# VectorE's scans, adds and per-job work laid out as one sequence per period

**Profile.** One profiled execution on the slowest core, in us unless ns is written; L12 is line 12 of the kernel. 1 busy time (PEld: TensorE's weight loads), 2 busy tenths in 40 slices (PEclk: granted clock), 3 DMA queues, 4 the chain that ended last, 5 costly groups with the idle time before them and its releaser, 6 DMA issues.

```text
span 3064.6 us, 48566 instructions
## 1 busy us (share of the span) xinstructions
PE 2777.9 (91%) x17480; PEld 1632.1 (53%) x17480; DVE 2777.4 (91%) x3280; ACT 1865.1 (61%) x3226; POOL 1208.1 (39%) x1157
## 2 busy tenths in 40 slices
PE   4987667999999999999999999999999998976599
PEld 2443324555555555655555565555555555544377
DVE  8559999999999999999999999999999999999833
ACT  6654536575766767585766767576766755353354
POOL 4325555353635444363535345364535520000000
PEclk9999998999999999999999999999999999999899
DMA  5977878989898998989899998989899997965521
GB/s 157 315 192 198 225 214 228 286 248 305 241 297 246 293 278 254 292 241 313 243 288 264 280 275 251 295 244 307 250 277 271 271 283 223 270 172 170 187 97 67
DMA packets 417583, 751.36 MB, mean 245 GB/s; under 512 B 41664, under 2 KB 281792, under 8 KB 417344
## 3 DMA queue, kind: packets, MB, share of 16 engines
q1 hardware_dynamic: 391920, 681.39, 77.4%
q10 hardware_dynamic: 25424, 66.86, 5.5%
HBM read 520.83 MB, written 227.28 MB: 244 GB/s over the span
## 4 chain that ended last, share of the span: by engine, by line
PE 29%; issue 26%; DVE 20%; POOL 17%; DMA 5%; ACT 2%; SPq 1%; POOLq 0%; DVEq 0%; ACTq 0%
PE ps_o L598 8%; PE ps_c L586 7%; PE ps_g L565 6%; POOL ln_x L926 5%; PE ps_x L565 4%; DVE hs L1118 4%; POOL lt L921 3%; DMA xg<-in_x_dram 3%; POOL ln_x L928 3%; POOL lt L922 3%; DVE hs L1081 3%; DVE hs L1100 2%; DVE slot L1120 2%; DVE slot L1081 2%; PE ps_x L559 2%
## 5 line engine op out<-in xcount | busy, mean ns | idle before, releaser
L586 PE MATMUL ps_c<-cb,wc 128*32 128x380 f32 (+1 forms) x9216 | 833.9, 498 | 24.2 <-ACT slot L734 17.5
L921 POOL TENSOR_SCALAR lt<-mv 128x3 f32<-128x3 f32 x192 | 214.4, 1117 | 1272.5 <-DVE mv L1063 1272.5
L598 PE MATMUL ps_o<-w_out_sb,sg 128*128 128x256 f32 x2016 | 550.4, 405 | 0.0
L565 PE MATMUL ps_g<-xt_g,w_in_sb 128*128 128x384 f32 x1440 | 511.4, 498 | 19.0 <-ACT xt_g L772 17.6
L586 PEld LDWEIGHTS ps_c<-cb,wc 128*32 128x32 f32 x9216 | 267.6, 111 | 475.9 <-issue 436.0
L565 PE MATMUL ps_x<-xt_x,w_in_sb 128*128 128x384 f32 x1424 | 505.9, 498 | 0.0
L598 PEld LDWEIGHTS ps_o<-w_out_sb,sg 128*128 128x128 f32 x2016 | 439.6, 258 | 72.4 <-issue 30.4
L797 ACT ACTIVATE ps_g<-ps_g,more 128x384 f32<-128x384 f32 x336 | 172.5, 552 | 380.5 <-PE ps_g L565 380.5
L565 PEld LDWEIGHTS ps_g<-xt_g,w_in_sb 128*128 128x128 f32 x1440 | 259.6, 189 | 262.4 <-issue 93.5
L772 ACT ACTIVATE xt_g<-ps_g,cols 128x384 f32<-128x384 f32 x336 | 206.7, 666 | 301.9 <-PE ps_g L559 301.4
L565 PEld LDWEIGHTS ps_x<-xt_x,w_in_sb 128*128 128x128 f32 x1424 | 257.8, 190 | 240.7 <-issue 96.7
(11 more groups left out here) (117 smaller groups left out, 4064.3 us busy)
## 6 DMA issues: line engine op xcount, KB each, us to landing
cb<-xin_scratch SPq DMA_DIRECT2D x768, 192.0 KB, 5.4
tab<-ratio_scratch SPq DMA_DIRECT2D x384, 384.0 KB, 5.1
xg<-in_x_dram SPq DMA_DIRECT2D x183, 384.0 KB, 6.2
xa<-in_x_dram SPq DMA_DIRECT2D x180, 384.0 KB, 5.1
xin_scratch<-xs SPq DMA_DIRECT2D x178, 384.0 KB, 5.8
scan_scratch<-slot SPq DMA_DIRECT2D x84, 768.0 KB, 7.9
sg<-scan_scratch SPq DMA_DIRECT2D x168, 384.0 KB, 4.3
out_dram<-xg ACTq DMA_DIRECT2D x168, 384.0 KB, 5.0
```

The lines of the kernel that those rows point to most:

```text
L565: ins = pe.matmul(ps_t[:, j, 0:JOB], w_in_sb[:, k, first + j * P:first + (j + 1) * P], src[:, k, :], start=(k == 0), stop=(k == KH - 1))
L586: ins = pe.matmul(acc[b][WIDE * g:WIDE * (g + 1), :, lo:hi], wc[:, j, g, dw + 1, b, :], cb[e][:, g, :, lo + dw:hi + dw], start=(dw == 0), ...
L598: ins = pe.matmul(o, parts[k].rearrange("c (p i) -> c i p", i=TILES)[:, t, :], w_out_sb[:, k, :], start=False, stop=(k == KH - 1))
L921: pool.tensor_scalar(lt[:, 0, :], mv[:, :, 1], 1.0, LN_EPS, ALU.mult, ALU.add).then_inc(ln_step, 1)
```

**Timings so far.**

| | us |
|---|---|
| median of 3 runs | 3064.63 (3063.11 to 3065.91) |
| profiled execution | 3066.35 |
| its span | 3064.6 |
| TensorE busy | 2777.9 (91%) |
| VectorE busy | 2777.4 (91%) |
| ScalarE busy | 1865.1 (61%) |
| GpSimd busy | 1208.1 (39%) |
| reset of the scan state at the end of periods 1 to 15, first and last | 502.8 and 2895.3 |

**Computes.**

```python
h = (x - mu) * rsqrt(var + LN_EPS) * ln_g + ln_b
x_in, gate = split(h @ w_in + b_in, 2)
gate = sigmoid(gate)
u = silu(conv3x3_depthwise(x_in, conv_w) + conv_b)
def ssm_scan(s):                       # a = clip(sigmoid(a_logit)), p = max(a**t, POW_MIN)
    return cumsum(s * ssm_b / p) * p * ssm_c + s * ssm_d
def bid(s):
    return 0.5 * (ssm_scan(s) + flip(ssm_scan(flip(s))))
y = 0.5 * (bid(u by rows) + bid(u by columns))
out = x + (y * gate) @ w_out + b_out
```

**Patch.** The loop over 12 jobs, each with two scan pairs and the job's work at fixed places, becomes a loop over the 24 pairs. Every pair does its forward scan, backward scan and two adds in that order. Two tables say at which of a pair's four places (before the forward scan, before the backward scan, before the first add, before the second) the residual of a job goes, and its gate product with the statistics behind it. The order of scans and adds among themselves is as before, and no instruction is added or removed.

```diff
@@ -1129,6 +1129,11 @@
                 dve.tensor_copy(state[:, 0:1], hs[:, L // 2 - 1:L // 2]).then_inc(state_saved, 1)
                 dve.tensor_copy(state[:, 1:2], hs[:, L // 2:L // 2 + 1]).then_inc(state_saved, 1)
 
+            RESIDUAL_AT = {(1, 0): 0, (3, 0): 1, (5, 0): 2, (7, 1): 3, (9, 1): 4, (11, 1): 5, (13, 2): 6, (15, 1): 7,
+                           (17, 0): 8, (18, 3): 9, (20, 3): 10, (22, 3): 11}
+            GATE_AT = {(1, 3): 0, (4, 0): 1, (6, 0): 2, (8, 0): 3, (10, 1): 4, (12, 1): 5, (14, 1): 6, (16, 0): 7,
+                       (17, 3): 8, (19, 2): 9, (21, 2): 10, (23, 3): 11}
+
             def period(n, par, x=False, conv=False, scan=False, gate=False):
                 static = isinstance(n, int)
                 if static and n == 0:
@@ -1148,28 +1153,30 @@
                     dve.scalar_tensor_tensor(out=sg[:, :, :], in0=ps_g[:, :, 0:JOB], scalar=1.0, in1=sg[:, :, :],
                                              op0=ALU.add, op1=ALU.mult).then_inc(y_done, 1)
 
-                def pair_scans(s, k):
+                def pair_scans(s, k, scans):
 
                     q = s // STEPS
                     phase, c = q // 2, HALF * (q % 2) + 2 * (s % STEPS) + k
                     src = ucf if phase == 0 else slotf[par]
-                    if c == HALF and q == 1:
+                    if c == HALF and q == 1 and 0 in scans:
 
                         settle_states(n)
                         dve.wait_ge(state_saved, 2 * n + 2)
                         add(n, par, 0, c - 1)
                         add(n, par, 0, PER_UNIT - c)
                         dve.wait_ge(d_added, (n + 1) * PER_UNIT)
-                    if c == 0 and q == 2:
+                    if c == 0 and q == 2 and 0 in scans:
                         dve.wait_ge(scan_f, before(n * (2 * PER_UNIT) + PER_UNIT))
                         dve.wait_ge(scan_b, n * (2 * PER_UNIT) + (PER_UNIT + 2))
                         add(n, par, 1, PER_UNIT - 1)
                         add(n, par, 1, 0)
                         dve.wait_ge(cols_added, (n + 1) * PER_UNIT)
-                    forward(n, src, phase, c)
-                    backward(n, src, phase, c)
-
-                def pair_adds(s, k, scans=(0, 1)):
+                    if 0 in scans:
+                        forward(n, src, phase, c)
+                    else:
+                        backward(n, src, phase, c)
+
+                def pair_adds(s, k, scans):
 
                     q = s // STEPS
                     phase, c = q // 2, HALF * (q % 2) + 2 * (s % STEPS) + k
@@ -1187,26 +1194,29 @@
                         dve.wait_ge(scan_b, pr + 3)
                         add(n, par, qq, PER_UNIT - c)
 
-                def step(s, e):
-                    gx, gg = x_job(n, s), g_job(n, s)
-                    if scan:
-                        if s == 0:
-
-                            dve.wait_ge(ucol_ready, (n + 1) * PER_UNIT)
-                        pair_scans(s, 0)
-                    if gate and scan and not (static and n == 2 and s == 0):
-                        add_residual(gg - 1, (s - 1) % 3)
-                    if scan:
-                        pair_adds(s, 0)
-                        pair_scans(s, 1)
-                    if gate:
-                        gate_values(gg)
-                    if x and has_x(n, s, 2):
-                        stats(gx + 2, e, pair_of(x_job, n, s, e) + 1)
-                    if scan:
-                        pair_adds(s, 1)
-
-                run_steps(step)
+                def job_work(i, r):
+
+                    s = RESIDUAL_AT.get((i, r))
+                    if s is not None and gate and scan and not (static and n == 2 and s == 0):
+                        add_residual(g_job(n, s) - 1, (s - 1) % 3)
+                    s = GATE_AT.get((i, r))
+                    if s is not None and gate:
+                        gate_values(g_job(n, s))
+                    s = GATE_AT.get((i, r))
+                    if s is not None and x and has_x(n, s, 2):
+                        stats(x_job(n, s) + 2, s % 2, pair_of(x_job, n, s, s % 2) + 1)
+
+                if scan:
+                    dve.wait_ge(ucol_ready, (n + 1) * PER_UNIT)
+                    for i in range(2 * PER_UNIT):
+                        job_work(i, 0)
+                        pair_scans(i // 2, i % 2, (0,))
+                        job_work(i, 1)
+                        pair_scans(i // 2, i % 2, (1,))
+                        job_work(i, 2)
+                        pair_adds(i // 2, i % 2, (0,))
+                        job_work(i, 3)
+                        pair_adds(i // 2, i % 2, (1,))
                 if scan:
                     dve.wait_ge(scan_f, before(n * (2 * PER_UNIT) + 2 * PER_UNIT))
                     dve.wait_ge(scan_b, n * (2 * PER_UNIT) + (2 * PER_UNIT + 2))
```

**Effect.** The kernel needs nearly the same time, 0.19% less.

The changed kernel took 3059.38 us (median of 20 runs, 3055.47 to 3066.21) against 3065.7 us for the kernel before in as many runs: a ratio of 0.9981, 95% interval 0.9974 to 0.9988. It is faster by 0.19%, about 6 us. The profiled execution has a span of 3056.4 us against 3064.6 us.

What follows compares the result with a forecast made beforehand. VectorE's work, tied with TensorE's, was taken to fill the period. Of its 54.8 us of waits, 12 and 8 us would stay and about 34 us go, giving 3031 us, between 3015 and 3052 us.

Steps and rivals of the forecast that it cites:

- the forecast 34 us: In the periods, VectorE's 54.8 us of waits ahead of gate products, less 12 and 8 us that stay, is about 34 us saved.
- The engines are tied: In the periods TensorE and VectorE are tied: four short jobs took 56.37 us, TensorE busy throughout and VectorE 54.16 us.
- some 20 us stay: Ahead of gate products, about 12 us of VectorE's 54.8 us of waits stay in last jobs and some 8 us elsewhere.
- Its two terms: Last job's wait of 1.01 us over 12 full periods, about 12 us; sum's reload at period starts and small misfits, some 8.
- What VectorE does fills the period: In the periods only VectorE's waits shorten the end, so at most its 54.8 us can go.
- The way to the other side: Tables and sums queued behind the output projection come late: 0.4 us in 168 jobs, 67 us, some 3098 us; slower 0.06.
- the unlikely rival: Late ratio tables and reloaded sums behind the output projection add 67 us against 34 us saved; chance of slower 0.06.
- TensorE's waits shrink with VectorE's: Ahead of the output projection, TensorE's 93.4 us of waits shrink along with VectorE's; no size given.
- Prologue and tail keep their times: The prologue, the periods without input or output side and the tail were to take the same time as before.

**Why the prediction was wrong.**

The kernel gained 6 us and not the forecast 34 us because VectorE's forward scans now wait for their tables of scan ratios: 39.4 us of such waits, 31.6 of them at two of the 24 pairs of a period (10 and 14, counted from 0), where SyncE now issues the table too late. The change took 45 us of waiting away from the gate product (54.8 to 9.8 us) and brought 38 us of it back ahead of forward scans (1.6 to 39.4 us). With the table reloads sent to a spare buffer and no scan waiting for a fresh one (the scans then read old ratios, and the scanned values are wrong), the changed kernel took 3030.27 us, while the kernel before with the same edit stayed at 3065.17 us; the difference, 34.9 us, is what the sequence is worth without that wait.

- *The engines are tied, and each waits for the other in turn.* Right. Without table waits TensorE was busy in all of seven jobs and VectorE in over 99% of them.
- *Of VectorE's 54.8 us of gate waits some 20 us stay, 12 of them in the last job and 8 at the sum's reload and at small misfits, and 34 us go.* The total held where no scan waits for a fresh table: 22.1 us stayed, and the gain was 34.9 us. Its two terms missed in opposite directions, 15.5 us in the last job and 6.6 us elsewhere, of which the sum's reload was 0.4; and the four runs of that kernel span 11 us, so that the gain agrees to 1 us is in part luck. In the changed kernel as it is, these sizes could not show: a scan that waits for its table makes the next gate product late, so the tanh is ready by then. With the even table loads alone put earlier the tanh wait was back at 20.3 us, from 8.8.
- *What VectorE does fills the period, so the sum is 54.8 - 12 - 8 and has no further term.* This is the step that failed. No term stood for the tables, though moving gate products against the scans also moves SyncE's queue against them. Before, in the period looked at, pair 14's table went out 0.03 us after its slot came free and had 9.9 us until its scan. After, it goes out 2.6 us late, with 7.1 us of work from the slot's release to the scan, so that 4.5 us are left for a load that took 6.1 us. The scan then waits 1.6 us, 20.3 us at this pair over all periods, and 11.3 us more at pair 10.
- *The way to the other side: tables and sums issued behind the output projection come late, 0.4 us in each of 168 jobs, 67 us.* The mechanism was there for the tables, at 39.4 us; for the sums it was not (0.7 us). The waits are few and long, 29 in all, 20 of them at two pairs of a period, not one in each job. It was priced as the unlikely rival when it belonged in the sum as a cost.
- *TensorE's waits shrink with VectorE's.* Wrong as things were: ahead of the output projection 93.4 us became 91.1 us. A scan held up by its table holds up the gate product behind it; without table waits TensorE's wait there was 74.6 us.
- *Prologue and tail keep their times.* Right: the reset of the scan state at the end of period 1 came at 502.4 us (502.8 before), and from the last reset to the end it was 170.0 us (169.3).

At pairs 10 and 14 the issuing order made the tables late, and not the traffic: with only the even table load moved ahead of the sum's load in SyncE's program, the same bytes, the waits there went from 31.6 us to nothing and the time to 3043.84 us (ratio to the kernel before 0.9933, 0.991 to 0.9956). With SyncE left alone and one gate product moved ahead of pair 14's scan, pair 14's wait went to nothing too, and the time to 3051.62 us. The lateness is thus a margin with two sides, when the load goes out and how much work covers it. The other 7.8 us of table waits, at pairs 2, 7, 8 and 9, are of another kind: those tables went out 0.02 to 1.7 us after their slot came free and reached the scan only 7.6 to 10.5 us after their issue.

The Trainium skill states, in "DMA: Bandwidth & Descriptors", section "Anatomy of one DMA — SWDGE (gpsimd) path", that the DMA engines do not wait on semaphores and that any such wait is made on the issuing sequencer before the dispatch. The traces agree: SyncE stood 512.3 us at the sum's load for the output projection, up from 439.6 us, and the tables behind it went out late. At pair 14, in the period looked at, that wait ended 0.3 us after the table's slot came free; the other 2.3 us went by while SyncE issued the sum's load, the input's load (after 0.9 us more of waiting for TensorE) and a store ahead of the table.

What stays open: with the even tables issued earlier 12.8 us of table waits were left, 10.7 of them at the odd tables of pairs 9 and 11, and the time was 13.6 us above that without table waits. Every table of these two pairs that a scan waited for went out 0.03 us after its slot came free and reached the scan 9.2 to 11.1 us after its issue, so an earlier turn in SyncE's queue cannot bring it sooner. What makes these transfers long, and whether another order of the other transfers or more work at these pairs would help, wasn't tested.

**What to carry to other kernels.**

When instructions of a full engine are moved against each other, every queue that is paced by them moves too: for each buffer that is refilled in a ring, note when its slot comes free, when its load is issued and when it is needed, and move the instructions only as far as the shortest such margin allows, or move the issue with them. In a queue that issues in order, a load that is free to go still waits for whatever the one ahead of it waits for. And one removed wait is worth only the distance to the next one: here 45 us of one became 38 us of another.

**What was not expected of the hardware.**

Table loads of 384 KB landed within 5.6 us at the median after the change and 5.1 us before, while the DMA engines were 0.82 to 0.98 busy in the stretches shown. That half a microsecond is a small part of what changed: the time between the issue of pair 14's table and the moment when its scan could have used it fell from 9.9 to 4.5 us. Single loads stray far from the median: with the even tables issued earlier, the median was 5.1 us, and tables of the same size issued 0.03 us after their slot came free reached the scan 9.2 to 11.1 us later in 16 cases. Sending the table reloads to HBM in place of the on-chip buffer left the kernel before at the same time (ratio 1.0, 0.999 to 1.0011).
